# A decoder on one core: the recurrent unit's norm and gates in one block, the cross attention's last batch in three parts, and constants of the self attention loaded ahead

## The chip, the cores and the metric

One core of a Trainium2 chip runs the whole program as one launch. The metric is device time in microseconds: the median of the timed runs. Of the kernel before there are three runs, with a median of 2008.52 us (2007.10 to 2011.79).

## The reference

Two layers of a decoder on x of 2048 rows (8 batches of 256) by 512 columns, in float32. Each part is added to x, and each part but the second operands sees x through a layer norm over the 512 columns:

```python
x = x + _L0_attn_ref(_layernorm(x), ...)      # recurrent unit: two 512x512 products, sigmoid, a linear scan along time
x = x + _L0_xattn_ref(_layernorm(x), ctx, mask, mask, ...)   # 16 heads; channels of x are the 256 rows, t and s the 512 columns
x = x + _L0_ffn_ref(_layernorm(x), ...)       # mixture of 8 experts, 2 a token
x = x + _L1_attn_ref(_layernorm(x), ...)      # self attention, 16 heads of 32
x = x + _L1_xattn_ref(_layernorm(x), ctx, ctx)
x = x + _L1_ffn_ref(_layernorm(x), ...)       # mixture of 16 experts and a shared one
```

In the recurrent unit alpha = exp(-8 softplus(forget) sigmoid(x Wg + bg)), beta = sqrt(1 - alpha^2 + 1e-6), and h_t = alpha_t h_(t-1) + beta_t sigmoid(x Wi + bi) x_t. In the cross attention the softmax's sums are over s, and the result is multiplied with the mask.

## The kernel before

The program is written engine by engine: each stage opens a block in which every engine has its own list of instructions, with semaphores between them. Nothing is planned by a tool; the order on each engine is the order in the source. A stage ends when all engines have ended, its semaphores are cleared and all engines meet at a barrier. SP (the sync engine) issues most transfers, in order, on one queue; ScalarE and POOL issue a few on queues of their own.

**Recurrent unit (`rg_lru`, L219).** `normalized_transpose` (L83) is a stage of its own. SP loads the identity and x in four lots of four tiles (a tile is 128 rows by 512), and then the six constants and weights (L253). VectorE takes statistics of lot i+1 (L152, L157), then normalizes lot i (L169); POOL makes the reciprocal root (L182, L185); TensorE transposes each tile (L198), and ScalarE moves it from one of two PSUM banks to `xT` (L214). Only when all 16 tiles are through and the stage has ended does the second block open. There ScalarE halves the biases and takes |lambda| and exp (L321 to L326), VectorE computes `decay` in a chain of small instructions that each wait for the one before (L370 to L381), and TensorE computes the gates of one step (256 tokens) in four chunks of 16 matmuls (L294). Two steps of gates run ahead, then a loop does gates and the transposes back (L304). ScalarE's `gate` (L334, L336, L340) and `step` (L349) and VectorE's squares, scan and sum (L386 to L411) follow.

**Cross attention (`cross_attend`, L762).** Eight batches of four groups of four heads. For each group TensorE computes the scores twice: once for the maxima (L932), three groups ahead, once with the maxima as added rows (L949); ScalarE takes exp (L1065), TensorE the values (L941), and ScalarE reads a group's sums out of PSUM into `total` (L1051). POOL splits the maxima in three bf16 parts and places them by transfers (`place_max`, L1089 to L1105). Once all four groups of a batch are read out, SP spreads the softmax's sums over 128 partitions (L852), VectorE inverts them (L1011, L1013), SP stores the inverses to DRAM (L858), reloads them spread over each head's 16 partitions (L863), POOL multiplies (`divide`, L1111) and adds x (L1117), and SP stores the batch (L845). For the last batch nothing is left to run beside that chain, and VectorE multiplies and adds (L1033, L1036).

**First mixture (`moe`, L1663).** SP loads x again from DRAM, eight pieces of two tiles (L1833, L1837; x stands with 16 rows to a partition), and behind them the router's tables (L1840, L1843). Statistics (L2117), normalization (L2129), transposes (L1910), the router's scores (L1921, L1929), and then a serial chain on VectorE that ranks and places the tokens (from L2148). SP loads three experts' weights, then the self attention's four weights (`prefetch`, L1152), and 2.5 MB of x as filler into `y_rows` (L1871). POOL gathers token rows into a ring (L2300) and tells ScalarE when a row block is ready (`tell_ready`, L2305). For each tile of 128 token slots TensorE does two products (L2002, L2010), VectorE copies the result into one of two buffers `y` (L2255), and SP stores it (L1883); after each expert SP loads the weights of the one three further on.

**Self attention (`self_attend`, L1155).** SP loads six constants (L1230, L1231). POOL gathers the two expert results of each token (L1446). In step n VectorE, after `ctx` (L1408), sums the gathered rows of tile n+2 into x (L1352), takes statistics (L1356, L1359), waits for POOL's root (L1436, L1438), and normalizes (L1361); then the bias of v (L1379), and last the sum with the dense product (L1417). TensorE transposes that normalized tile (L1243) between the transposes of `ctx` (L1294) and the dense product (L1302), which waits for ScalarE's copy `ctxT` (L1335). The next step's q (L1253) reuses the dense product's bank and waits for the sum.

## Time and profile before

| what | value |
|---|---|
| median of the runs | 2008.52 us |
| the profiled execution's own time | 2010.97 us |
| its span, first to last instruction | 2009.2 us |
| TensorE matmul busy | 1757.9 us (87%) |
| VectorE, ScalarE, POOL busy | 975.6, 650.4, 458.9 us |
| granted TensorE clock, mean | 0.936 |

The row of TensorE's busy share in 40 slices of 50 us each, and the granted clock under it, in tenths:

```profile
PE   6994958999999914999969999978979999999987
...
PEclk9996986999999956999979999989989999999989
```

A digit 9 means 90% or more. Busy time of an engine is no critical time by itself: time can only be won where the engine that sets the end of a stretch is idle, or where its work goes. The low digits in slices 1, 4 to 5, 15 to 16, 21 and 27 are stage starts and ends. A row of a timeline gives start, duration, engine, line, operation, output and inputs, and, in brackets, how long the engine had idled and what ended that. The recurrent unit fills about the first 167 us, the cross attention's two stages run to 732, the first mixture to 1020.

### The profile page before, as it was taken

The numbers are of one execution on the slowest core, as the hardware profiler recorded it, in microseconds if no ns is written. First come the engines' busy times: TensorE is split into PE (matmuls) and PEld (weight loads), VectorE is DVE, ScalarE is ACT, GpSimd is POOL, SyncE is SP. The second block draws the span as 40 slices with busy tenths as digits, with TensorE's granted clock in tenths as the row PEclk, the third lists the DMA queues.
The fourth block names the chain that finished last, engine by engine and source line by source line (L and its number), as shares of the span: only waits on it lengthen the run. The fifth ranks groups of instructions, "written<-read, shape, count | busy, mean of one in ns | idle before, by whom it ended". The sixth has DMA issues, their size and how long they took to land. (4 is left out here: it accounts for less than half of the span.)

```text
span 2009.2 us, 38201 instructions
## 1 busy us (share of the span) xinstructions
PE 1757.9 (87%) x13196; PEld 1093.2 (54%) x13196; DVE 975.6 (49%) x1878; ACT 650.4 (32%) x1181; POOL 458.9 (23%) x566
## 2 busy tenths in 40 slices
PE   6994958999999914999969999978979999999987
PEld 5882431222222213888856766743444458888866
DVE  5566977888888444222225555536654211111111
ACT  3561432777777812322211111102221012222211
POOL 1001224244444411410012122100011112332332
PEclk9996986999999956999979999989989999999989
DMA  3013899588885349643121111004251036485652
GB/s 128 11 42 144 291 289 156 95 133 130 132 132 91 43 144 328 206 152 107 45 76 41 38 47 38 31 22 153 93 195 51 21 116 188 106 237 149 170 117 37
DMA packets 141471, 237.29 MB, mean 118 GB/s; under 512 B 24096, under 2 KB 70104, under 8 KB 140752
## 3 DMA queue, kind: packets, MB, share of 16 engines
q1 hardware_dynamic: 103216, 167.49, 32.0%
q0 software_dynamic: 18784, 43.40, 9.6%
q10 hardware_dynamic: 19392, 25.43, 3.6%
q8 instruction: 40, 0.66, 0.1%
q14 instruction: 39, 0.32, 0.1%
HBM read 166.04 MB, written 69.57 MB: 117 GB/s over the span
## 5 line engine op out<-in xcount | busy, mean ns | idle before, releaser
L2002 PEld LDWEIGHTS moe_gu_ps<-moe_xsT,moe_wgu 128*128 128x128 f32 (+1 forms) x3104 | 359.2, 188 | 44.6 <-issue 43.3
L2002 PE MATMUL moe_gu_ps<-moe_xsT,moe_wgu 128*128 128x128 f32 (+1 forms) x3104 | 362.3, 276 | 4.5 <-issue 3.8
L1006 DVE TENSOR_REDUCE xatt_neg_max<-xatt_s_ps 128x1 f32<-128x512 f32 x512 | 318.6, 684 | 57.7 <-PE xatt_s_ps L932 57.3
L1065 ACT ACTIVATE xatt_probs<-xatt_s_ps 128x1024 f32<-128x1024 f32 x256 | 250.9, 1020 | 94.3 <-PE xatt_s_ps L949 94.2
L2249 DVE TENSOR_TENSOR moe_act_t<-moe_gate,moe_gu_ps 128x128 f32<-128x128 f32 (+1 forms) x194 | 55.4, 287 | 284.6 <-ACT moe_gate L2077 284.6
L2010 PE MATMUL moe_y_ps<-moe_wd,moe_act_t 128*128 128x512 f32 (+1 forms) x388 | 182.4, 601 | 6.6 <-DVE moe_act_t L2249 6.6
L2077 ACT ACTIVATE moe_gate<-moe_gu_ps 128x128 f32<-128x128 f32 (+1 forms) x194 | 53.6, 276 | 390.1 <-PE moe_gu_ps L2002 390.0
L2300 POOL DMA_INDIRECT moe_ring<-moe_xn,moe_slot_token x92 | 88.7, 965 | 184.6 <-ACT moe_xs L2066 52.6
L932 PE MATMUL xatt_s_ps<-xatt_k,xatt_q 102*128 102x512 bf16 x320 | 110.1, 386 | 1.4 <-DVE xatt_neg_max L1006 0.6
L2010 PEld LDWEIGHTS moe_y_ps<-moe_wd,moe_act_t 128*128 128x128 f32 (+1 forms) x388 | 68.6, 193 | 64.1 <-issue 38.9
L932 PE MATMUL xatt_s_ps<-stacks_k,stacks_q 102*128 102x512 bf16 x192 | 76.3, 440 | 27.4 <-DMA xatt_ident<-in_ident 24.9
L949 PE MATMUL xatt_s_ps<-xatt_q,xatt_k 105*128 105x512 bf16 x320 | 94.6, 379 | 0.8 <-ACT xatt_probs L1065 0.2
L2313 POOL DMA_INDIRECT out<-moe_y,moe_slot_row x32 | 50.8, 1587 | 176.3 <-DVE moe_y L2257 97.8
L2257 DVE TENSOR_SCALAR moe_y<-moe_y_ps,moe_slot_weight 128x512 f32 x40 | 30.0, 751 | 120.0 <-PE moe_y_ps L2010 100.5
L1952 PE MATMUL moe_gu_ps<-moe_ring,moe_wgu 128*128 128x512 f32 (+1 forms) x192 | 85.6, 606 | 1.2 <-ACTq L2051 1.2
L941 PE MATMUL xatt_out_ps<-xatt_probs,xatt_v 128*32 128x512 f32 x640 | 85.2, 604 | 0.7 <-ACT xatt_probs L1065 0.7
L932 PEld LDWEIGHTS xatt_s_ps<-xatt_k,xatt_q 102*128 102x128 bf16 x320 | 24.9, 97 | 97.4 <-DVE xatt_neg_max L1006 63.9
L1550 PE MATMUL cattn_s_ps<-cattn_xn,cattn_src 128*128 128x512 f32 x128 | 57.8, 607 | 12.2 <-DVE cattn_xn L1592 12.2
L1910 PE MATMUL moe_y_ps<-moe_ident,moe_ring 128*128 128x128 f32 x128 | 23.0, 340 | 50.6 <-DMA moe_rw<-in_moe_router 39.6
L932 PEld LDWEIGHTS xatt_s_ps<-stacks_k,stacks_q 102*128 102x128 bf16 x192 | 15.9, 99 | 93.3 <-DVE xatt_neg_max L1006 50.6
L1253 PE MATMUL sattn_q_ps<-sattn_xT,attn_wq 128*128 128x128 f32 x512 | 64.2, 286 | 0.9 <-ACT sattn_xT L1326 0.9
L1446 POOL DMA_INDIRECT sattn_result<-y_rows,attn_pos x32 | 33.9, 1061 | 134.2 <-POOLq L53 126.3
(267 smaller groups left out, 2658.0 us busy)
## 6 DMA issues: line engine op xcount, KB each, us to landing
moe_wd<-in_moe_w_down SPq DMA_DIRECT2D x24, 512.0 KB, 7.4
moe_wgu<-in_moe_w_gate SPq DMA_DIRECT2D x16, 704.0 KB, 4.8
moe_wgu<-in_moe_w_up SPq DMA_DIRECT2D x16, 704.0 KB, 6.7
y_rows<-moe_y SPq DMA_DIRECT2D x37, 256.0 KB, 2.2
v_aug<-xproj_v_out SPq DMA_DIRECT2D x8, 1024.0 KB, 5.1
moe_xn<-moe_ring ACTq DMA_DIRECT2D x8, 1024.0 KB, 7.0
k_parts<-xproj_part ACTq DMA_DIRECT2D x16, 384.0 KB, 6.4
q_parts<-xproj_part ACTq DMA_DIRECT2D x16, 384.0 KB, 3.6
```

What stands on the lines that cost most here:

```text
L932: nc.tensor.matmul(s1_ps[:, s1_bank(g, job)], q[slot][0:MAX_ROW, h, t * P:(t + 1) * P], k[slot][0:MAX_ROW, h, :], start=True, stop=True).t ...
L941: mm = nc.tensor.matmul(out_ps[at, :], v[slot][:, t, at], probs[:, 2 * (t % 2) + h // 2, h % 2], start=(t == 0), stop=(t == S_TILES - 1), ...
L949: mm = nc.tensor.matmul(s2_ps[:, pair, r], k[slot][0:DEPTH, h, t * P:(t + 1) * P], q[slot][:, h, :], start=True, stop=True)
L1006: nc.vector.tensor_reduce(neg_max[g % 2][:, j:j + 1], s1_ps[:, bank], AX.X, ALU.max, negate=True).then_inc(max_done, 1)
L1065: nc.scalar.activation(probs[:, u % 4], s2_ps[:, u % 2], ACT.Exp).then_inc(exp_done, 1)
L1253: mm = nc.tensor.matmul(out[:, m * P:(m + 1) * P], w[:, c, m * P:(m + 1) * P], xT[s][:, c], start=(c == 0), stop=(c == DC - 1))
L1550: mm = nc.tensor.matmul(s_ps[:, e], src[s][:, c, e * P:(e + 1) * P], xn[s][:, c], start=(c == 0), stop=(c == CC - 1))
L1952: mm = nc.tensor.matmul(gu_ps[0:size, 2 * (m % 2) + g], sgu[:, g, c, at:at + size], xT[:, c, b * BLK:(b + 1) * BLK], start=(c == 0), stop= ...
L2002: mm = nc.tensor.matmul(gu_ps[0:size, m, g * P:(g + 1) * P], wgu[s][:, g, c, at:at + size], xsT[:, c], start=(c == 0), stop=(c == DC - 1))
L2010: mm = nc.tensor.matmul(y_ps[:, 0], act_t[0:size, m], wd[s][0:size, m], start=(m == 0), stop=(m == FT - 1))
L2249: nc.vector.tensor_tensor(act_t[0:size, m], gate[0:size, m], gu_ps[0:size, m, P:2 * P], ALU.mult).then_inc(act_done, 1)
L2300: pool.indirect_dma_start(ring[:, at:at + D], None, xn_rows[:, :], bass.IndirectOffsetOnAxis(ap=slot_token[:, n:n + 1], axis=0)).then_inc( ...
```

## The change

Four things. (1) `normalized_transpose` is gone; norm and gates of the recurrent unit share one block, with the transposes of lots 1 to 3 between halves of the first two steps' gates, and VectorE's decay chain stands ahead of the statistics. (2) The last batch of the cross attention is divided in three parts (groups 0 and 1, group 2, group 3), each with its own sums, inverses and stores; the third part's transfers are split between SP's and ScalarE's queues. The rows of x for the first mixture are copied into SBUF by the cross attention itself: batches 0 to 4 during batch 6, batch 5 at its end, the last two batches (32 partitions) when everything is stored. The mixture waits for these four transfers and loads no x. (3) The self attention's constants are loaded together with its weights, by SP in the first mixture after expert 0's last result. (4) In the self attention the sums and statistics of a tile (`prepare`) are split from `normalize` and stand one step earlier, before the sum with the dense product; POOL's order follows.

```diff
@@ rg_lru: SP, TensorE, ScalarE, VectorE
+                load_x(0)
+                for dst, src in ((lam, forget), (bi, b_in), (bg, b_gate)):
+                    sp.dma_start(dst[:], src).then_inc(small_loaded, 16)
+                load_x(1)
+                sp.dma_start(ident[:], ident_dram).then_inc(ident_loaded, 16)
+                for k in (2, 3):
+                    load_x(k)
+                for dst, src in ((wi, w_in), (wg, w_gate)):
+                    sp.dma_start(dst[:], src.rearrange("(c p) e -> p c e", p=P)).then_inc(w_loaded, 16)
+                for k in range(4, NT // 2):
+                    load_x(k)
...
-                pe.wait_ge(w_loaded, 16 * LOADS)
+                transpose_xn(0)
+                pe.wait_ge(w_loaded, 16 * 2)
                 for i in range(2):
-                    gates(i)
+                    for half in range(2):
+                        pe.wait_ge(xT_read, LOT * (2 * i + half + 1))
+                        gates(i, range(HALF * half, HALF * (half + 1)))
+                        if 2 * i + half + 1 < LOTS:
+                            transpose_xn(2 * i + half + 1)
...
+                move_xn(0)
+                act.wait_ge(decay_done, 1)
+                for i in range(2):
+                    for half in range(2):
+                        gate(i, i, range(HALF * half, HALF * (half + 1)))
+                        if 2 * i + half + 1 < LOTS:
+                            move_xn(2 * i + half + 1)
+                root(0, 0)
...
+                statistics(0)          # after the decay chain
+                for i in range(LOTS):
+                    if i + 1 < LOTS:
+                        statistics(i + 1)
+                    normalize(i)
@@ cross_attend
+        PARTS_AT = ((0, 2), (2, 3), (3, 4))
+        def spread_part(eng, i, heads=range(GROUP)):
+            g0, g1 = PARTS_AT[i]
+            eng.wait_ge(den_set, len(PARTS_AT))
+            eng.wait_ge(out_read, 1 + GROUPS * (B - 1) + g1)
+            rows = ROW_TILE // GROUPS
+            for h in heads:
+                row = ROW_TILE * h + HD
+                eng.dma_start(den_part[i][ROW_TILE * h + rows * g0:ROW_TILE * h + rows * g1],
+                              total[1][row:row + 1, g0:g1].rearrange("p g (j c) -> p (g j) c", j=rows)).then_inc(part_sums[i], 16)
+        def store_part_inverses(eng, i): ...   # waits last_inv, stores den_part[i] to inverses[B - 1 + i]
+        def load_part_inverses(eng, i, heads=range(GROUP)): ...   # waits part_stored[i] and ratio_done, loads inv[:, g0:g1]
+        def store_part(eng, i, heads=range(GROUP)): ...   # waits part_x[i], stores x[1][:, g0:g1]
+        def next_rows(eng, p0, p1, r0=0, r1=16):
+            eng.dma_start(x_next[p0:p1, r0:r1],
+                          x_out[16 * p0:16 * p1].rearrange("(p r) t -> p r t", r=16)[:, r0:r1]).then_inc(x_here, 16)
...
+                        if known and b == B - 2 and g == 1:
+                            next_rows(sp, 0, 16 * (B - 3))
                         if g == 0:
                             spread_sums(b - 1, 1 - s)
                         if g == 1:
                             spread_inverses(b - 1)
+                    if known and b == B - 1:
+                        spread_part(sp, 0)
+                        store_part_inverses(sp, 0)
+                        load_part_inverses(sp, 0)
+                        spread_part(sp, 1)
                     if not first:
                         store_x(b - 1, 1 - s)
...
+                store_part_inverses(sp, 1)
+                spread_part(sp, 2, range(GROUP // 2))
+                load_part_inverses(sp, 1)
+                store_part(sp, 0)
+                load_part_inverses(sp, 2, range(GROUP // 2))
+                store_part(sp, 1)
+                store_part(sp, 2, range(GROUP // 2))
+                sp.wait_ge(x_stored[0], 16 * GROUP * (B // 2))
+                for i in range(len(PARTS_AT)):
+                    sp.wait_ge(part_out[i], 16 * GROUP)
+                sp.sem_inc(sp_seen, 1)
+                for r in (0, 8):
+                    next_rows(sp, 16 * (B - 2), P, r, r + 8)
...
+                invert_part(0)         # VectorE: reciprocal, times mask
+                finish_part(0)         # products with inv, sums with x
+                invert_part(1)
+                invert_part(2)
+                finish_part(1)
+                finish_part(2)
...
+                late = range(GROUP // 2, GROUP)      # ScalarE, after the last read-out
+                spread_part(act, 2, late)
+                store_part_inverses(act, 2)
+                load_part_inverses(act, 2, late)
+                store_part(act, 2, late)
@@ SelfAttendWeights
+        self.others = ((self.ident, ident_dram), (self.bqk, b_qk), (self.seen, mask_dram), (self.bv, b_v.to_broadcast([P, D])),
+                       (self.bd, b_dense.to_broadcast([P, D])),
+                       (self.kept, other_dram.unsqueeze(1).to_broadcast([P, self.HEADS_HERE, self.BLK])))
@@ moe
-                if prefetch is not None:
-                    prefetch(sp)
...
+                        if e == 0:
+                            prefetch(sp)
                         if e + WSLOTS < E:
                             load_expert(e + WSLOTS)
@@ self_attend, VectorE's step and POOL's loop
                         normalize(n + 2, s)
                     if more:
                         bias_v(n + 1, 1 - s)
+                    if not isinstance(n, int) or n + 3 < STEPS:
+                        prepare(n + 3, 1 - s)
                     dve.wait_ge(based, n + 1)
                     dve.wait_ge(d_full, n + 1)
...
                 for n in range(STEPS):
-                    if n + FIRST < STEPS:
-                        power(n + FIRST, n % 2)
-                    if n + 4 < STEPS:
-                        gather(n + 4)
                     pool.wait_ge(xn_done, n + 1)
                     pool.sem_inc(xn_seen, 1)
                     nc.gpsimd.tensor_tensor(tile(n), tile(n), bd[:], ALU.add).then_inc(based, 1)
+                    if n + 3 < STEPS:
+                        power(n + 3, (n + 1) % 2)
+                    if n + 5 < STEPS:
+                        gather(n + 5)
```

## Rows read from the trace of the kernel before

**Rows 1.** Timeline, head of the recurrent unit: start us, us, engine line operation, [idle before].

```profile
7.38 2.47 DVE L152 BATCH_NORM_STATS2 lru_ln_stats<-lru_x 128x6 f32<-128x512 f32 x4 [6.20 <-DMA lru_x<-in_x]
...
14.97 1.28 ACT L214 ACT_TABLE_LOAD   x1 [14.97 <-PE lru_ln_xT_ps L198]
...
19.08 0.60 ACT L214 ACTIVATE lru_xT<-lru_ln_xT_ps 128x512 f32 x1 [0.25 <-PE lru_ln_xT_ps L198]
...
32.74 1.96 PE L294 MATMUL lru_gates_ps<-lru_xT,lru_wi 128*128 128x256 f32 x8 [1.68 <-ACTq L319]
...
37.99 0.47 ACT L334 ACTIVATE lru_th_g<-lru_gates_ps,lru_half_bg 128x256 f32<-128x256 f32 x1 [4.72 <-DVE lru_decay L381]
...
60.44 1.89 PE L294 MATMUL lru_gates_ps<-lru_xT,lru_wi 128*128 x8
```

**Rows 2.** Windows: us, busy per engine (instructions), clock, transfer share, GB/s.

```profile
5.00:10.00 5.00, 0.00 (x0) 0.00 (x0) 2.48 (x5) 0.00 (x0) 0.00 (x0) 1.00 1.00 369
...
25.00:30.00 5.00, 3.64 (x19) 3.02 (x20) 1.46 (x4) 3.44 (x7) 0.00 (x0) 0.72 0.00 0
...
635.00:640.00 5.00, 4.81 (x29) 1.69 (x25) 4.37 (x8) 3.28 (x5) 1.60 (x5) 1.00 0.70 111
```

**Rows 3.** Timeline from the cross attention's last read-out to the routing.

```profile
707.60 2.42 SPq L852 DMA_DIRECT2D xatt_den<-xatt_total  x4
...
713.72 1.73 SPq L863 DMA_DIRECT2D xatt_inv<-inverses  x4
...
720.01 2.50 DVE L1033 TENSOR_TENSOR xatt_total<-xatt_total,xatt_inv 128x512 f32<-128x512 f32 x4 [7.88 <-DMA xatt_inv<-inverses]
...
724.94 2.67 SPq L845 DMA_DIRECT2D x<-xatt_x  x4
...
732.16 0.36 SPq L1833 DMA_DIRECT2D attn_x<-x  x1
...
735.75 1.28 DVE L2117 BATCH_NORM_STATS2 moe_stats<-attn_x 128x6 f32<-128x512 f32 x2 [2.79 <-DMA attn_x<-x]
...
742.10 1.88 DVE L2129 TENSOR_SCALAR moe_ring<-attn_x,moe_mean_var,moe_rstd 128x512 f32<-128x512 f32 x4
...
746.48 5.24 PE L1910 MATMUL moe_y_ps<-moe_ident,moe_ring 128*128 128x128 f32 x24 [39.57 <-DMA moe_rw<-in_moe_router]
...
767.91 0.29 DVE L2148 TENSOR_REDUCE moe_most<-moe_r_ps 128x16 f32<-128x128 f32 x1 [9.24 <-PE moe_r_ps L1929]
```

**Rows 4.** Timeline of POOL in the last batch but one.

```profile
637.49 0.28 POOL L1089 CAST xatt_m_part<-xatt_m_full 16x128 bf16<-16x128 f32 x1 [8.18 <-ACT xatt_m_full L1057]
...
642.30 4.54 POOL L1111 TENSOR_TENSOR xatt_total<-xatt_total,xatt_inv 128x2048 f32<-128x2048 f32 x1 [1.03 <-DMA xatt_inv<-inverses]
...
649.31 0.28 POOL L1089 CAST xatt_m_part<-xatt_m_full 16x128 bf16<-16x128 f32 x1 [2.47 <-ACT xatt_m_full L1057]
```

**Rows 5.** Timeline, first mixture: first expert's first copy, SP's stores of expert 0.

```profile
795.60 0.63 ACT L2066 ACTIVATE moe_xs<-moe_ring 128x512 f32<-128x512 f32 x1 [26.73 <-POOLq L2305]
...
807.23 23.49 SPq L1883 DMA_DIRECT2D y_rows<-moe_y  x5
```

**Rows 6.** Self attention's start: second row's sum; gathers' landing (min/median/max).

```profile
1029.17 0.75 DVE L1352 SCALAR_TENSOR_TENSOR attn_x<-sattn_result,attn_pos_weights,attn_x 128x512 f32<-128x512 f32 x1 [2.37 <-DMA sattn_result<-y_rows,attn_pos]
...
DMA to landing us min/median/max: 3.3/3.6/6.8
```

**Rows 7.** Self attention: who waited for the normalized tile; then one step's timeline.

```profile
  PE sattn_xT_ps L1243: 32.2, 15
...
1157.43 0.79 ACT L1335 ACTIVATE sattn_ctxT<-sattn_k_ps 128x128 f32<-128x128 f32 x4 [9.66 <-PE sattn_k_ps L1294]
...
1158.34 0.66 PE L1243 MATMUL sattn_xT_ps<-sattn_ident,sattn_xn 128*128 128x128 f32 x4 [0.94 <-DVE sattn_xn L1361]
...
1158.83 3.60 PE L1302 MATMUL sattn_q_ps<-attn_wd,sattn_ctxT 128*128 128x512 f32 x8
...
1162.65 0.69 DVE L1417 TENSOR_TENSOR attn_x<-attn_x,sattn_q_ps 128x512 f32 x1 [3.77 <-PE sattn_q_ps L1302]
```

More of the change, by code:

```diff
@@ L426, in _ @@
                 add(STEPS - 1)
+            @block.gpsimd
+            def _(pool):
+                pool.wait_ge(const_set, 2)
+                for i in range(LOTS):
+                    pool.wait_ge(aggr_done, LOT * (i + 1))
+                    nc.gpsimd.tensor_tensor(var_eps[:, i % 2], mean_var[:, i % 2, :, 1], eps[:], ALU.add).then_inc(eps_added, 1)
+                    pool.wait_ge(eps_added, i + 1)
+                    nc.gpsimd.tensor_tensor(rstd[:, i % 2], var_eps[:, i % 2], minus_half[:], ALU.pow).then_inc(rstd_done, 1)
 HEADS, HD = 16, 16
@@ L819, in cross_attend @@
         out_view = x_out.rearrange("(b g h d) t -> b h d g t", g=GROUPS, h=GROUP, d=HD)
+        parts_seen = [st.sem(f"parts_seen{i}") for i in range(3)]
         def by_batch(eng, body, pairs):
@@ L1021, in batch @@
                             inverse(b - 1)
+                for i in range(len(PARTS_AT)):
+                    nc.vector.memset(den_part[i][:], 1.0).then_inc(den_set, 1)
                 for m in range(AHEAD):
@@ L1420, in _ @@
                 nc.vector.memset(minus_half[:], -0.5).then_inc(consts, 1)
-                for n in range(FIRST):
-                    normalize(n, n)
-                dve.wait_ge(loaded, 16 * LOADS)
+                prepare(0, 0)
+                normalize(0, 0)
+                prepare(1, 1)
+                normalize(1, 1)
+                dve.wait_ge(weights.loaded, weights.count)
                 nc.vector.tensor_scalar(bq_scaled[:], bqk[:, 0], SCALE, None, ALU.mult).then_inc(consts, 1)
@@ L1863, in _ @@
                     load_expert(e)
-                if prefetch is not None:
-                    prefetch(sp)
                 if by_slot is not None:
-                    for i in range((A - CERTAIN + 1) // 2):
-                        sp.wait_ge(x_in_tiles[i], 16)
+                    sp.wait_ge(*x_here)
                     sp.sem_inc(seen_sp, 1)
@@ L2382, in build @@
     with Stage(nc, "attn") as st:
-        weights = SelfAttendWeights(st, *(a[f"attn_{n}"] for n in ("wq", "wk", "wv", "wd")))
         x3 = st.sb("x", [P, NT * D])
+        x3_here = st.sem("x_here")
+        with Stage(nc, "stacks") as ss:
+            stacks = Stacks(ss, range(3))
+            cross_project(nc, x1, a["ctx"], a["mask"], a["mask_cols"], a["xattn_wq"], a["xattn_bq"], a["xattn_wk"], a["xattn_bk"],
+                          a["xattn_wv"], a["xattn_bv"], q_parts, k_parts, q_mask, k_mask, v_aug, stacks)
+            cross_attend(nc, x1, a["mask_den"], q_parts, k_parts, q_mask, k_mask, v_aug, stacks, inverses, a["ident"], x2,
+                         x3[:].rearrange("p (r t) -> p r t", r=NT), x3_here)
+        weights = SelfAttendWeights(st, *(a[f"attn_{n}"] for n in ("wq", "wk", "wv", "wd", "bqk", "bv", "bd", "seen", "other")),
+                                    a["ident"])
         pos = st.sb("pos", [P, TOP, NT], I32)
```

347 lines of the change are left out of this document (148 added, 199 removed).

## The prediction, made before the changed kernel ran

> **What bounds the kernel now.** I read the page first: TensorE is busy in 87% of the span, but its row by slices has dips, and only work in those dips can go. Then the timeline across each dip that the edits touch, the windows for the rate of the transfers, and the waits by source. Four stretches matter. The recurrent unit first normalizes everything and only then starts its gates, at 32.74 us; from there TensorE runs without a gap [rows 1]. Behind the cross attention's last read-out (707.6) hangs one serial chain of small transfers and short VectorE work; the next stage starts at 732.16, its first statistics at 735.75, its first matmul at 746.48 and the routing on VectorE at 767.91 [rows 3]: TensorE has nearly nothing to do for 60 us. The experts of the first mixture then run on TensorE at an even pace of 5.8 us a tile [rows 5]. The self attention starts with a wait for two gathered rows [rows 6], and in each step TensorE waits 0.94 us for the normalized tile [rows 7].
>
> The profiled execution took 2010.97 us for a span of 2009.2, 2.45 above the median of the runs (2008.52). I sum against the span and take the difference off the median.
>
> **1. Recurrent unit: +1.6 us (a loss).** Removed: one stage end, and the wait of the gates for all four lots. But VectorE's two dozen linked small instructions for the decay now stand ahead of the statistics. Before, they cost ScalarE's 4.72 us of waiting [rows 1] beside the first gates. Now: the three small vectors lie in the queue behind half a megabyte instead of one; the statistics that began at 7.38 waited for a full megabyte, half of which is 1.4 us at 369 GB/s [rows 2], so the vectors land at 5 to 6; I take 5.3, since the first issue also comes sooner. Then a table load, 1.28, four small activations, 0.6 (the block opens at 32.74, ScalarE's wait begins at 37.99 − 4.72 = 33.27), and the chain, 4.72: the statistics begin at 11.9 instead of 7.38. From there to the last move of the first lot it took 19.68 − 7.38 − 1.28 (the table load, already paid) = 11.0 [rows 1], so the first gates can start at 22.9. The gates of steps 0 and 1 take 60.44 − 32.74 = 27.7. Between their halves lie three lots of transposes: ScalarE ends its chunk's activations, then four tiles go through two PSUM banks. Below: four moves of 0.60 = 2.4; above: the first lot as it ran, from the end of its table load (16.25) to 19.68, 3.4, and about one more for the transposes ahead of it: 4.4; I take 3.8, nearer to how it ran. Sum 22.9 + 27.7 + 11.4 = 62.0 against 60.44. From there the loop is as before (TensorE without gaps), so the 1.6 stays. Ends: −3 (short gaps, early vectors) to +5.
>
> **2. Cross attention's last batch in parts: −8.0 us at the first statistics.** Groups 0 to 2 are divided while the last one is still computed; VectorE's maxima are all done by then, and SP's queue only waits. What is left after 707.6 is the third part, half on SP's queue, half on ScalarE's. Spread, inverse and store took 713.72 − 707.60 = 6.1 [rows 3], of which four issues 2.42; with two issues a queue 1.2 less: 712.5. SP first ends the stores of part 0, four issues of 0.66, queued behind the loads of part 1 (four of 0.43, from 708.8): free at 713.3, last issue 713.7. Four loads took 720.01 − 713.72 = 6.3; the last of them 6.3 − 1.3 = 5.0 with 512 KB in flight, now 128 KB: 2.3 (between 2 and 4). So 716.0. One product and one sum instead of four: 1.3, 717.3. Two store issues, the last at 718.0, landing 2.5 later: 720.5. Only now may the last 32 partitions of the new x be read, 1 MB in two transfers. From issue to statistics the first half megabyte took 735.75 − 732.16 = 3.6, of it 1.4 data [rows 2, 3]: 2.2 fixed. The data: 2.8 us at 369 GB/s, the rate into 128 partitions; 6.6 at 159 GB/s, the rate into groups of 16 (111 GB/s at a share of 0.70, [rows 2]). I take 5.0. Statistics at 720.6 + 2.2 + 5.0 = 727.8 instead of 735.75. The stage end (SP's 727.6 to 732.16, part of it landing) now lies beside that landing. Ends: 725.5 to 731.
>
> The Trainium skill, "SBUF — State Buffer", section "Door 1: The DMA port swizzle", has a transfer's bandwidth hang on how many of 16 ports its partitions reach; partitions 96 to 127 reach 8, half the full rate, which is 5.7 us by the row's 369 GB/s and a result of 1990; with the full rate, 2.8 us, it would be 1987. The slow row into 16-partition groups agrees with it.
>
> **3. The mixture's front: −3.5 us more.** TensorE waited till 746.48 for the router's weights, queued behind 4 MB of x [rows 3]. Now it can start as soon as the first lot is normalized: VectorE began that at 742.10, 6.35 after the first statistics, TensorE about 0.5 later. From its first matmul to the routing it took 767.9 − 746.5 = 21.4, so 28.3 in all instead of 767.9 − 735.75 = 32.2: −3.9 if VectorE, whose lots were ready ahead of TensorE before, keeps up; I take −3.5 (ends −2 and −3.9). Together with term 2: −11.5 at the routing. What follows there is a serial chain on VectorE and does not change. The gathers behind it gain nothing from the emptier queues: ScalarE's first copy waited for POOL, which issues six gathers before it tells of the first [rows 5].
>
> **4. Prefetch of the self attention behind expert 0: +1.0 us.** Its ten transfers (4.85 MB) and expert 3's weights (1.5 MB) now stand on SP's queue between the stores of expert 0 and 1, at 369 GB/s 17 us. Queued behind them is the store of expert 1's first tile; y has two buffers, so the copy of its third tile, due 16.6 us after expert 0's last store, waits until about 20. The five stores of expert 0 are 5.8 apart [rows 5], and TensorE computes the next tile's first products meanwhile, so of the 3.4 I charge it 1 (an estimate). Ends: 0 and 6. The same 5.1 MB no longer stand in front of the routing, at no gain (term 3).
>
> **5. Self attention, start: −3.0 us.** The second gathered row was summed at 1029.17 after a wait; its landing was the slowest of 32 (6.8 us against a median of 3.6, [rows 6]), with the six constant loads in flight. Without them 3.2 less; I take 3.0 (ends 1.5 and 3.5). All behind it follows.
>
> **6. Self attention, steps: −7.5 us.** Sums and statistics of a tile move to the step before, so the transposes need not wait: they start 0.94 earlier. Then the dense matmul waits for ScalarE's ctxT, which ends at 1157.43 + 0.79 = 1158.22, so it starts at 1158.3 instead of 1158.83: 0.53 a step [rows 7]. There are 15 such waits, one of them the stage's start, so 14 steps: 7.5. The moved work (two sums of 0.75, statistics 0.7, aggregate 0.2, gaps: 2.9) falls behind the v bias, in front of the add, where VectorE idled 3.77; that leaves some 1.3 beside the earlier matmul. If the gathers came late there, the add would be late, and behind it the next step's q; they are issued two steps ahead. Ends: −4 (half the cover gone) and −9. The bias add on POOL and the constants cost nothing: both have whole steps of time. Memsets of the three parts (under 0.3) lie ahead of a wait for transfers.
>
> Within the last but one batch, the copy of batches 0 to 4 into x (2.6 MB) stands on SP's queue ahead of the inverse's store. At 369 GB/s that is 7 us: POOL's division at 642.30 comes some 7 us later, its next split (649.31, idle 2.47 before it, [rows 4]) about 5; the split serves TensorE two groups on, so nothing waits: 0.
>
> **Sum:** 1.6 − 8.0 − 3.5 + 1.0 − 3.0 − 7.5 = −19.4; 2008.5 − 19.4 = 1989.
>
> **Rivals.**
> A. The recurrent unit loses more: during its sparse transposes the granted clock fell to a mean of 0.72 over 25 to 30 us, that is to 1.2 GHz for part of it [rows 2]. That mean is 2.8 us at half the clock, 1.4 us of work. If each of the three gaps brings 2.8 to 5.6 us of that, 4 to 8 are lost: up to 1997. Against it: the gates keep TensorE wholly busy on both sides. 0.15.
> B. The last rows come late: the chain of part 3 isn't shorter, since SP's queue is the bottleneck and the reload takes 6.6. Terms 2 and 3 shrink to −5: 1996. For it: SP issues 18 transfers after 707. 0.15.
> C. The other side: the copy of batches 0 to 4. POOL stands in its division until the inverse comes, and its split for group 28 behind it; TensorE reaches that group some 18 us after 649.31 (an estimate: the split runs two groups ahead, and 649.31 − 637.49 = 11.8 is one). It decides where the copy takes more than some 16 us (165 GB/s); beyond, each us is paid. At 159 GB/s it is nearly free; at 60 GB/s (44 us) it costs 28: 2017, slower than before. Only the second case loses, and the rows into 128 partitions speak against it: 0.04.
> D. It doesn't do what it says for the self attention: the add becomes the last wait, term 6 falls to 0: 1997. 0.06.
>
> **Numbers.** The forecast has 0.60; its own range, from the terms' ends taken as independent, is 1983 to 1996. With A, B and D the range is 1981 to 2001. About 0.2%, 4 us, is what a measurement can tell from no change: faster by more holds for the forecast, A, B, D: 0.93; within it 0.03 (several shortfalls together); slower 0.04 (C).
>
> **What would show it.** First gates near 23 us and the loop's first at 62; the first statistics of the mixture 20 us after the last read-out instead of 28; the routing 11 to 12 us earlier relative to that read-out; no wait of the transposes in the self attention's steps and a period 0.5 us shorter; one short stall near the copy of expert 1's third tile. A routing less than 8 us earlier, a wait of TensorE for the parts of the maxima in batches 6 and 7, or gates that start after 27 us would prove me wrong.

## The result and the profile after

The changed kernel took 2007.16 us against 2011.53 (medians of 20 runs each). The ratio on record is 0.9983 of before, 95% interval 0.9976 to 0.9990, some 3.4 us faster; the medians alone differ by 4.4 (the three runs of before that stand ahead of the prediction had 2008.52). 19.4 were forecast, and 2001 was the high end of the range, so the time lies above it. The profiled execution has a span of 2004.8 us, 4.4 under before, so its stages can be compared one by one. The two rows by slices of 50 us, as for the kernel before:

```profile
PE   5993967999999935799979999978979999999987
...
PEclk9996995999999966899989999988989999999999
```

Slice 15, the cross attention's end, is fuller (3 instead of 1), but slice 17, which was full, is 7: something was won and given back within 100 us. The starts of the same work in both timelines say where (us):

| point | before | after | difference |
|---|---|---|---|
| recurrent unit, the loop's first gates | 60.44 | 63.27 | +2.8 |
| cross attention, last product with the values | 705.85 | 707.44 | +1.6 |
| first mixture, first statistics | 735.75 | 731.00 | -4.8 |
| its routing on VectorE | 767.91 | 761.63 | -6.3 |
| its first expert product | 798.09 | 787.94 | -10.2 |
| first product of expert 1 | 829.30 | 819.93 | -9.4 |
| first product of expert 2 | 852.74 | 856.62 | +3.9 |
| last copy of a result | 1016.21 | 1020.05 | +3.8 |
| self attention, first transposes | 1032.82 | 1033.18 | +0.4 |
| its first dense product | 1064.36 | 1063.05 | -1.3 |
| its last dense product | 1343.72 | 1340.08 | -3.6 |
| end of the span | 2009.2 | 2004.8 | -4.4 |

Up to the first expert product the change is 10.2 us ahead; expert 1 alone, 36.7 us long instead of 23.4, loses 13.3. The timeline there (start, us, engine, line, operation, in brackets the idle time ahead and what ended it):

```profile
821.64 0.40 SPq L1200 DMA_DIRECT2D attn_wq<-in_attn_wq  x1
...
823.36 3.69 SPq L1200 DMA_DIRECT2D attn_wd<-in_attn_wd  x1
...
826.15 0.69 DVE L2295 COPY moe_y<-moe_y_ps 128x512 f32 x1 [1.75 <-PE moe_y_ps L2049]
...
834.65 0.64 SPq L1202 DMA_DIRECT2D attn_kept<-in_attn_other  x1
...
835.33 6.82 SPq L1856 DMA_DIRECT2D moe_wgu<-in_moe_w_gate  x1
...
842.74 0.71 SPq L1859 DMA_DIRECT2D moe_wd<-in_moe_w_down  x1
...
845.11 0.69 DVE L2295 COPY moe_y<-moe_y_ps 128x512 f32 x1 [14.98 <-SPq L1918]
...
846.04 3.78 PE L2049 MATMUL moe_y_ps<-moe_wd,moe_act_t 128*128 128x512 f32 x4 [10.39 <-DVE moe_act_t L2289]
```

SP issues the ten transfers of the prefetch from 821.64 on and then expert 3's weights, the first of which holds its queue for 6.82 us; it comes back to the stores at 845. VectorE's copy at 826.15 is that of expert 1's first tile; the second was due 5.73 later, at 831.9, and ran at 845.11, released by SP's line 1918. TensorE stood idle for 10.39 us of that. In windows of that stretch (us, busy and instructions of TensorE, its weight loads, VectorE, ScalarE, POOL, then clock, transfer share, GB/s) the granted clock is at 0.50, the lower of the two levels (1.2 GHz), behind the idle time:

```profile
836.00:841.00 5.00, 0.00 (x0) 0.00 (x0) 0.00 (x0) 0.81 (x2) 0.94 (x1) 0.68 1.13 344
...
841.00:846.00 5.00, 0.00 (x0) 0.00 (x0) 0.90 (x3) 0.00 (x0) 0.00 (x0) 0.50 0.92 262
...
846.00:851.00 5.00, 4.96 (x11) 2.89 (x12) 0.88 (x2) 0.00 (x0) 0.00 (x0) 0.50 0.56 185
```

So the four matmuls at 846.04 take 3.78 us instead of 1.88, and the 32 behind them 4.61 instead of 3.73: 2.8 us, with the idle time 13.2. How much the clock adds differs: in `a4_gather_first` below, which keeps the prefetch as it is, the same four take 3.57 us and the 32 behind them 3.73.

The recurrent unit [rows 1], the cross attention's end [rows 3] and the mixture's start [rows 5] after:

```profile
5.39 0.20 ACT L220 ACTIVATE lru_half_bi<-lru_bi 128x4 f32<-128x4 f32 x1 [3.31 <-DMA lru_bg<-in_lru_b_gate]
...
10.55 0.17 DVE L298 TENSOR_SCALAR lru_decay<-lru_sp_tmp 128x4 f32<-128x4 f32 x1
...
21.39 3.75 PE L185 MATMUL lru_gates_ps<-lru_xT,lru_wi 128*128 128x256 f32 x8 [0.73 <-issue]
...
32.52 1.11 PE L176 MATMUL lru_xT_ps<-lru_ident,lru_xn 128*128 128x128 f32 x8 [1.12 <-ACT lru_xT L231]
...
34.32 2.00 PE L185 MATMUL lru_gates_ps<-lru_xT,lru_wi 128*128 128x256 f32 x8 [0.69 <-ACT lru_xT L231]
```

```profile
709.25 2.25 ACTq L802 DMA_DIRECT2D xatt_den_part<-xatt_total  x2
...
714.47 0.38 ACTq L807 DMA_DIRECT2D inverses<-xatt_den_part  x1
...
716.62 0.82 ACTq L816 DMA_DIRECT2D xatt_inv<-inverses  x2
...
719.36 0.69 DVE L1060 TENSOR_TENSOR xatt_total<-xatt_total,xatt_inv 128x512 f32<-128x512 f32 x1 [1.53 <-DMA xatt_inv<-inverses]
...
720.81 0.85 ACTq L824 DMA_DIRECT2D x<-xatt_x  x2
...
723.26 0.79 SPq L828 DMA_DIRECT2D attn_x<-x  x2
...
731.00 2.47 DVE L2157 BATCH_NORM_STATS2 moe_stats<-attn_x 128x6 f32<-128x512 f32 x4 [4.51 <-DMA attn_x<-x]
...
737.23 3.80 PE L1949 MATMUL moe_y_ps<-moe_ident,moe_ring 128*128 128x128 f32 x16 [28.73 <-DVE moe_ring L2169]
...
761.63 0.29 DVE L2188 TENSOR_REDUCE moe_most<-moe_r_ps 128x16 f32<-128x128 f32 x1 [11.32 <-PE moe_r_ps L1968]
...
782.03 1.11 POOL L2340 DMA_INDIRECT moe_ring<-moe_xn,moe_slot_token  x1 [34.35 <-DVE moe_slot_token L2302]
...
785.46 0.63 ACT L2105 ACTIVATE moe_xs<-moe_ring 128x512 f32<-128x512 f32 x1 [22.87 <-POOLq L2345]
```

ScalarE's first copy stands at 785.46, 3.43 behind POOL's first gather; before it was 7.28 behind. And one step of the self attention [rows 7]:

```profile
1138.87 3.70 PE L1342 MATMUL sattn_q_ps<-attn_wd,sattn_ctxT 128*128 128x512 f32 x8 [0.44 <-ACT sattn_ctxT L1374]
...
1142.10 1.00 POOL L1493 DMA_INDIRECT sattn_result<-y_rows,attn_pos  x1 [0.19 <-issue]
...
1142.50 1.82 PE L1312 MATMUL sattn_s_ps<-sattn_k,sattn_q 32*32 32x32 f32 x128
...
1142.79 0.69 DVE L1461 TENSOR_TENSOR attn_x<-attn_x,sattn_q_ps 128x512 f32 x1 [1.78 <-PE sattn_q_ps L1342]
...
1143.41 0.94 POOL L1493 DMA_INDIRECT sattn_result<-y_rows,attn_pos  x1 [0.30 <-issue]
...
1144.25 3.84 PE L1293 MATMUL sattn_q_ps<-sattn_xT,attn_wq 128*128 128x128 f32 x32
```

TensorE's wait for the normalized tile is gone, the dense product waits 0.44 for ScalarE's ctxT, and VectorE is free for the sum 1.78 us before the dense product ends. But the 128 small matmuls of the scores take 1.82 instead of 1.29, with two gathers of POOL beside them.

### The profile page after: what moved, and what is told of

Read it like the earlier page. It is cut to its first block and busy times, and to the rows that moved or that the text cites. A ratio compares the mean times of both kernels' runs of the same rounds, so it can differ in the third digit from the quotient of the medians.

```text
span 2004.8 us, 38116 instructions
## 1 busy us (share of the span) xinstructions
PE 1766.8 (88%) x13196; PEld 1098.0 (55%) x13196; DVE 979.4 (49%) x1885; ACT 645.9 (32%) x1179; POOL 456.6 (23%) x566
## 5 line engine op out<-in xcount | busy, mean ns | idle before, releaser
L1342 PE MATMUL sattn_q_ps<-attn_wd,sattn_ctxT 128*128 128x512 f32 x128 | 60.6, 618 | 7.9 <-ACT sattn_ctxT L1374 7.9
L949 PEld LDWEIGHTS xatt_s_ps<-stacks_k,stacks_q 102*128 102x128 bf16 x192 | 15.9, 99 | 92.5 <-DVE xatt_neg_max L1023 50.5
L2295 DVE COPY moe_y<-moe_y_ps 128x512 f32 x37 | 25.6, 692 | 81.3 <-PE moe_y_ps L2049 66.3
L185 PE MATMUL lru_gates_ps<-lru_xT,lru_wi 128*128 (+1 forms) x256 | 62.7, 389 | 2.8 <-ACT lru_xT L231 2.1
```

Of the source, the lines that this page charges most:

```text
L185: mm = nc.tensor.matmul(gates_ps[:, e, g], w[:, c, e * P:(e + 1) * P], xT[:, c, bass.ds(i * STEP, STEP)], start=(c == 0), stop=(c == DC - 1))
L949: nc.tensor.matmul(s1_ps[:, s1_bank(g, job)], q[slot][0:MAX_ROW, h, t * P:(t + 1) * P], k[slot][0:MAX_ROW, h, :], start=True, stop=True).t ...
L1342: mm = nc.tensor.matmul(d_ps[:], ctxT[:, c], wd[:, c], start=(c == 0), stop=(c == DC - 1))
```

## The experiments

All are edits of the changed kernel; ratios are to the kernel before, whose medians on their chips were 2011.6 to 2012.9 us.

**The prefetch: its place in SP's queue, or its traffic?** VectorE may copy a result into `y` only when the semaphore `y_free` has been counted up, here called the leave. SP's loop over an expert's tiles gives it when it enters an iteration:

```python
with sp.Fori(first, end) as n:
    sp.wait_ge(scattered, 16 * n + 1)
    sp.sem_inc(y_free, 1)          # the copy of tile n + 1 waits for this
```

`a1_front` loads everything where the weights were loaded before:

```diff
+                prefetch(sp)       # behind load_expert(0) to load_expert(2)
...
-                        if e == 0:
-                            prefetch(sp)
```

> Undoes the place of the prefetch alone: weights and constants of the self attention are loaded where the weights were before, behind the first three experts' weights. Theory (SP's loop gives VectorE leave to copy the next tile only when it enters the next iteration, so the copy of expert 1's second tile waits for the whole prefetch): the 13.3 us that the first mixture lost between its 6th and 10th tile are gone; the first gathers meet the 4.85 MB in the queues again and the first copy of ScalarE comes 7.3 us after POOL's first issue instead of 3.4, so 3.9 are given back: 1997.8, 0.9932 of before. Rival (it was the traffic of 6.35 MB as such, not SP's place, that held the experts): the same bytes now lie in front, TensorE waits there for its first weights or rows, and the total stays within 2 us of 2007.

Measured: 0.9940 (0.9918 to 0.9962), 2001.9 us. Expert 1 takes 23.6 us again, and the front pays, 2 us more than expected:

```profile
784.46 1.12 POOL L2340 DMA_INDIRECT moe_ring<-moe_xn,moe_slot_token  x1 [34.24 <-DVE moe_slot_token L2302]
...
791.26 0.63 ACT L2105 ACTIVATE moe_xs<-moe_ring 128x512 f32<-128x512 f32 x1 [26.24 <-POOLq L2345]
```

6.8 us from POOL's first gather to ScalarE's first copy instead of 3.43, and another 2.0 are lost until the first expert product at 795.71 (11.25 behind the first gather instead of 5.91). So the 3.9 us at the gathers in the changed kernel came from queues without the self attention's weights; why the first product is late by another 2.0 here stays open.

`a2_pieces` divides the prefetch:

```diff
-                        if e == 0:
-                            prefetch(sp)
+                        prefetch(sp, e)    # e < 4: matrix e; e == 4: the six constants
```

> One of the four weight matrices behind each of the experts 0 to 3, the six constants behind expert 4. Theory of the leave to copy: at most 1 MB + 1.5 MB behind one expert, 8.6 us at the 291 GB/s that the prefetch reached, under the 10.7 us until the second copy of the next expert is due: no stall, 13.3 us less than the changed kernel, 1994, 0.991 of before, and the first gathers keep their 3.4 us. Rival (traffic as such): the same bytes still move while experts 1 to 5 compute, so a part of the loss stays, over 4 us.

Measured: 0.9901 (0.9884 to 0.9919), 1994.0 us, the number of the theory: the whole stall is gone (expert 1 takes 23.6 us) and the gathers keep their gain (first expert product at 787.47).

`a3_e5` moves it whole (`if e == 5`):

> The whole prefetch behind expert 5 instead of 0; no expert weights follow it there. Theory of the leave to copy: 4.85 MB take 16.7 us at 291 GB/s, 6.0 more than the 10.7 us until the second copy of expert 6 is due; TensorE stalls 6 us once, near the second tile of expert 6, so the total is 7 us under the changed kernel: 2000, 0.9945 of before. Rival (traffic as such): all rows are gathered and all expert weights loaded by then, so nothing is held up: 13 us less, 1994.

Measured: 0.9908 (0.9892 to 0.9923), 1994.2 us: TensorE doesn't stall, the rival's number. SP's queue shows why the theory's size was off:

```profile
956.71 0.40 SPq L1200 DMA_DIRECT2D attn_wq<-in_attn_wq  x1
...
964.04 1.38 SPq L1202 DMA_DIRECT2D attn_kept<-in_attn_other  x1
```

The ten issues took 8.7 us (956.71 to 965.4), under the 10.2 that lie in the changed kernel between the first issue and the due copy (821.64 to 831.9); in the changed kernel the same ten took 13.7 and expert 3's three 8.1. 4.85 MB in 8.7 us would be 557 GB/s, while the windows of 5 us from 955 to 970 show 141, 392 and 380: the issues run ahead of the data, and the leave hangs on the issues, not on bytes by a rate. This run alone would suit the traffic too. `a6_pool` keeps time and traffic and takes away only SP's part:

```diff
-                        if e == 0:
-                            prefetch(sp)
...
+                        if n == 26:                # POOL, behind the 30th gather
+                            prefetch(pool)
```

> The same ten transfers of the prefetch at the same time as in the changed kernel (beside the last tiles of expert 0, ahead of the 31st gather), but issued by POOL; SP's queue holds the stores and the expert weights alone. Theory (the copy of expert 1's second tile waits for SP to come back from the prefetch, not for the traffic): no stall, about 13 us less than the changed kernel, 1994, 0.991 of before; POOL's own gathers come later, which the ring covers. Rival (the traffic of 4.85 MB beside the gathers and expert 3's weights holds the experts up): the stall stays, 2007.

Measured: 0.9926 (0.9902 to 0.9950), 1995.2 us. POOL issues the same transfers from 821.51 to 828.5, and the copy of expert 1's second tile runs on time:

```profile
821.51 0.85 POOL L1200 DMA_DIRECT2D attn_wq<-in_attn_wq  x1
...
827.24 1.23 POOL L1202 DMA_DIRECT2D attn_kept<-in_attn_other  x1
...
830.81 0.69 DVE L2293 COPY moe_y<-moe_y_ps 128x512 f32 x1 [1.75 <-PE moe_y_ps L2047]
```

Expert 1 takes 23.5 us; one copy of expert 2, at 844.54, waits 2 us for SP's leave, and TensorE's next products nearly cover it. The traffic is not the cause; the place in SP's queue is.

**The self attention: why did the scores become slower?** `a4_gather_first`:

```diff
-                    if n + 3 < STEPS:
-                        power(n + 3, (n + 1) % 2)
                     if n + 5 < STEPS:
                         gather(n + 5)
+                    if n + 3 < STEPS:
+                        power(n + 3, (n + 1) % 2)
```

> In the self attention POOL issues the gathers of a step ahead of the inverse root instead of behind it, some 2 us earlier, while TensorE runs the dense product. Theory (the 128 small matmuls of the scores take 1.76 instead of 1.22 us because POOL issues gathers beside them): they take 1.22 again, the period of a step falls from 18.96 to 18.42 in 11 steps, 5.9 us less than the changed kernel: 2001, 0.995 of before. Rival 1 (the transfers of the rows, not their issue, or VectorE's sums beside the dense product, slow them): the scores still take 1.76, no gain. Rival 2 (gathers issued beside the dense product slow that instead): its 8 matmuls take over 3.7 us, under 2 us gain.

Measured: 0.9952 (0.9939 to 0.9966), 2002.8 us, 6.2 under the changed kernel by the ratios. The scores take 1.29 again, the dense product stays at 3.70, a step at 18.42:

```profile
1139.10 1.00 POOL L1493 DMA_INDIRECT sattn_result<-y_rows,attn_pos  x1 [14.06 <-DVE attn_x L1392]
...
1140.94 1.29 PE L1312 MATMUL sattn_s_ps<-sattn_k,sattn_q 32*32 32x32 f32 x128
```

`d1_gather_ctx` puts the gathers beside the other block of small matmuls:

```diff
                     if n + 5 < STEPS:
+                        pool.wait_ge(k_full, n + 3)
                         gather(n + 5)
```

> In the self attention POOL issues the two gathers of a step when TensorE has ended the keys, so beside the other block of 128 small matmuls (probabilities by values), not beside the scores. Theory (any dense block of small matmuls is slowed while POOL issues gathers): the scores fall to 1.22 us from start to next, the block of the context rises from 1.22 to some 1.8; the step stays near 18.9 us and the total at that of the changed kernel, 2007, 0.998 of before. Rival (only the scores are sensitive, through their operands or what VectorE does beside them): both blocks take 1.22, 18.4 us a step, 2001, 0.995 of before.

Measured: 0.9972 (0.9961 to 0.9982), 2005.9 us, 18.95 us a step:

```profile
1140.99 1.29 PE L1312 MATMUL sattn_s_ps<-sattn_k,sattn_q 32*32 32x32 f32 x128
...
1149.55 1.82 PE L1325 MATMUL sattn_xT_ps<-sattn_v,sattn_probs_t 32*32 32x32 f32 x128
...
1150.46 1.00 POOL L1493 DMA_INDIRECT sattn_result<-y_rows,attn_pos  x1 [10.06 <-PE sattn_k_ps L1293]
```

Now the scores take 1.29 and the context 1.82: either block of 128 matmuls of 32x32 can pay the 0.53 us. The starts of the single matmuls in the traces show where. Each slowed block has two pauses, in which for 0.18 to 0.21 and for 0.27 to 0.28 us no matmul starts; between them the matmuls run at their usual pace. The first begins with a gather's issue (within 0.07 us), the second 0.36 us behind that. In all 11 slowed steps of the changed kernel it is the second gather's issue (in the step shown 1143.41, pauses from 1143.34 and 1143.78), in all 11 of `d1_gather_ctx` the first one's (1150.46, pauses from 1150.44 and 1150.82). In `a4_gather_first` these two moments of the second issue (1140.40 and 1140.76) fall ahead of the scores, which begin at 1140.94, and no score has a pause, though the issue lasts to 1141.36. So the loss hangs on the first 0.6 us of an issue. Why the first issue of the changed kernel (1142.10), whose later moment reaches from 1142.46 into the scores' first 0.2 us, leaves no pause there stays open. Rival 1 of the first run (the rows' transfers) falls too, since in `a4_gather_first` these transfers (issued at 1139.10, landed 3.6 us later by the median) run beside the scores, which take 1.29. From the first dense product to the last this run takes 272.15 us, 7.2 less than the kernel before.

**The recurrent unit.** `b1_decay_later` moves VectorE's chain behind `normalize(0)`:

> VectorE's decay chain stands behind the first normalized lot instead of ahead of the statistics. Theory (the chain and its wait for the three vectors set the start of the gates): statistics begin at 4 to 5 and wait for the second half megabyte, the first gates start at 16 to 17 instead of 21.4, the loop's first at 58.3 instead of 63.3; 5 us less than the changed kernel, 2002, 0.9958 of before. Rival 1 (the gates' weights, 2 MB behind 2 MB of x in the queue, land at 18 or later): 2 to 3 us less. Rival 2 (an earlier start only lengthens the stretch at half the clock): under 2 us less.

Measured: 0.9958 (0.9945 to 0.9972), 2002.0 us, the theory's number; the first gates start at 17.59 instead of 21.39, the loop's first at 59.18 instead of 63.27. Eight matmuls in between took 3.46 us instead of 2.00 (50.48, granted clock 0.55 from 50.5 to 54), so rival 2 takes a part.

**The last rows of x.** `b2_batch7`:

```diff
                 spread_part(act, 2, late)
+                act.wait_ge(x_stored[0], 16 * GROUP * (B // 2))
+                next_rows(act, 16 * (B - 2), 16 * (B - 1))
...
-                    next_rows(sp, 16 * (B - 2), P, r, r + 8)
+                    next_rows(sp, 16 * (B - 1), P, r, r + 8)
```

> The rows of the last batch but one go into partitions 96 to 111 earlier, on ScalarE's queue, so that only batch 7's half megabyte into partitions 112 to 127 is left at the end instead of 1 MB into 96 to 127, which took 7.74 us from the issue to the first statistics. Theory from the row of the transfers into 16 partitions (159 GB/s): 3.3 us of data instead of 5.5, 2.2 us earlier, 0.9972 of before. Rival by the Trainium skill, SBUF — State Buffer, section on the port swizzle: 16 neighbouring partitions reach 4 of the 16 ports, 32 reach 8, so half the data at half the rate takes as long; no gain, 0.9983.

Measured: 0.9996 (0.9987 to 1.0005); the changed kernel had 0.9983 (0.9976 to 0.9990), so no gain and rather a loss:

```profile
717.03 0.35 ACTq L828 DMA_DIRECT2D attn_x<-x  x1
...
718.63 0.37 ACTq L807 DMA_DIRECT2D inverses<-xatt_den_part  x1
...
724.86 0.84 ACTq L816 DMA_DIRECT2D xatt_inv<-inverses  x2
...
731.32 0.79 SPq L828 DMA_DIRECT2D attn_x<-x  x2
...
738.59 2.47 DVE L2159 BATCH_NORM_STATS2 moe_stats<-attn_x 128x6 f32<-128x512 f32 x4 [4.05 <-DMA attn_x<-x]
```

From the issue to the first statistics 7.27 us instead of 7.74: half the data, nearly the same time. And the rows that went early, at 717.03, stand ahead of the store of part 3's inverses on ScalarE's queue: their loads follow it by 6.2 us (718.63 to 724.86) instead of 2.15. `d4_wide` takes the same megabyte into all partitions:

```diff
-                    next_rows(sp, 16 * (B - 2), P, r, r + 8)
+                    sp.dma_start(x_next[:, 12 + r:14 + r], ...)     # r = 0, 2: 4 KB each of 128 partitions
```

> The last megabyte of x goes into all 128 partitions, 8 KB each, instead of 32 KB each into partitions 96 to 127, which are filled with the rows of x ahead of the cross attention during batch 6: the first mixture gets wrong rows and routes otherwise, so only the time from the issue of the two transfers to the first statistics is read, 7.74 us in the changed kernel. Theory (a transfer into 32 neighbouring partitions has half the rate): 2.8 us of data instead of 5.5, 5.0 in all. Rival (the time lies in the reading of rows written just before, or in the two transfers' fixed parts): over 7.

```profile
725.87 0.84 SPq L919 DMA_DIRECT2D attn_x<-x  x2
...
731.02 2.47 DVE L2161 BATCH_NORM_STATS2 moe_stats<-attn_x 128x6 f32<-128x512 f32 x4 [1.87 <-DMA attn_x<-x]
```

5.15 us. With 1 MB into 128 partitions at rate R and into 32 at R/2, the two times (5.15 and 7.74) give 2.6 us of data at the full rate, 405 GB/s, and 2.6 fixed; half a megabyte into 16 at R/4 would then take as long as the megabyte, 7.74, measured 7.27. The Trainium skill, "SBUF — State Buffer", section "Door 1: The DMA port swizzle", has it so: 32 neighbouring partitions of this range reach 8 ports of 16, 16 reach 4. Two of the three times fix R and the fixed part, the third agrees within 7%. A rate that hangs only on the bytes for each partition (8, 32 and 32 KB) would suit these three as well, with some 4.3 us fixed; but in the kernel before half a megabyte into 128 partitions was there 3.6 us after its issue [rows 3], less than that fixed part.

**Together.** `c1_together` has the pieces, the gathers first, the later decay chain and batch 6's early rows:

> Four of the edits together: the prefetch in pieces behind experts 0 to 4, the gathers of the self attention ahead of the inverse root, the decay chain behind the first normalized lot, batch 6's rows early. If they lie one behind the other on the path they add up: 13.3 + 6.0 + 5 + 2.2 under the changed kernel, 1981, 0.985 of before; without the gain of the rows 1983.

Measured: 0.9878 (0.9863 to 0.9893), 1986.9 us; 0.0028 less gained than the sum of its parts as I had them, and the early rows cost here too (6.1 us between the inverses' store and their loads). `d2_together` leaves them out:

> Three edits together: the prefetch in pieces behind experts 0 to 4, the gathers ahead of the inverse root, the decay chain behind the first normalized lot; without the early rows of batch 6, which cost 2.6 us alone. Their ratios to before, each alone, lie 0.0082, 0.0031 and 0.0025 under that of the changed kernel (0.9983); if they lie one behind the other on the path: 0.9845 of before, 1980.

Measured: 0.9858 (0.9842 to 0.9873), 1982.8 us. `d3_split` adds a finer order in the recurrent unit:

```diff
-                        gates(i, range(HALF * half, HALF * (half + 1)))
-                        if 2 * i + half + 1 < LOTS:
-                            transpose_xn(2 * i + half + 1)
+                        for e in range(HALF):
+                            gates(i, [HALF * half + e])
+                            if 2 * i + half + 1 < LOTS:
+                                transpose_xn(2 * i + half + 1, (2 * e, 2 * e + 1))
```

> As the run before it, and in the recurrent unit the four tiles of a lot are transposed two and two behind each chunk of gates, ScalarE moves them ahead of the second chunk's activations, and VectorE's decay chain stands behind the second normalized lot. Theory (the 3.96 us between two halves are two rounds through two PSUM banks behind ScalarE's activations): only 1.0 of transposes and about 1.9 of waiting are left, 1.1 less three times, 3.2 us under the run before it: 0.983 of before. Rival (TensorE then waits for the second lot to be normalized, or falls to half its clock more often): no gain or a loss.

Measured: 0.9843 (0.9830 to 0.9857), 1982.3 us. The halves lie 9.66 us apart instead of 10.97, 1.3 less each:

```profile
28.98 1.99 PE L185 MATMUL lru_gates_ps<-lru_xT,lru_wi 128*128 128x256 f32 x8 [0.74 <-ACT lru_xT L232]
...
38.65 1.99 PE L185 MATMUL lru_gates_ps<-lru_xT,lru_wi 128*128 128x256 f32 x8 [0.74 <-ACT lru_xT L232]
```

Against the run before it the difference of the totals (0.0015) is no more than their intervals. Both beat the two kernels of this study: some 29 us under before, where the change alone won 3.4.

## Why the prediction was wrong

- **Term 4, the prefetch (+1.0, ends 0 and 6): the step that failed; it measured +13.3.** I let the copy of expert 1's third tile wait, for a free buffer, with 16.6 us of cover against 20. The copy waits for a leave that SP gives from inside its loop, so the second tile's copy is the first to wait, with 10.2 us of cover; and SP was held for 23.5. TensorE's next products covered 2.8 of the 13.2 us, and its clock, at the lower level behind the idle time, cost 2.8 again. The wait stood in the code that I had read: my mistake was to ask when the buffer is free, and not which instruction says so and behind what it is queued. My range for this term left no room for a whole queue's time.
- **Term 6, the steps of the self attention (-7.5): the second step that failed; measured -2.3.** The steps of its sum hold: no wait of the transposes, a dense product that waits for ctxT, an add with 1.78 us of cover (1.3 forecast), so rival D falls. What I left out is what POOL does: its gathers follow the statistics, and these now end beside the scores. A step took 18.96 instead of the forecast 18.35 until the gathers end, then 18.42 (18.88 before). That any gain is left comes mostly from two of the last steps of before, 19.8 us long, now 18.42. There no gathers stood between POOL's root and its sum with the bias any more, the sum ran beside VectorE's normalization, and that took 1.49 us instead of 0.55:

```profile
1289.96 1.25 POOL L1464 TENSOR_TENSOR attn_x<-attn_x,sattn_bd 128x512 f32<-128x512 f32 x1
1290.01 1.49 DVE L1361 TENSOR_SCALAR sattn_xn<-attn_x,sattn_mean_var,sattn_rstd 128x512 f32 x1 [0.94 <-POOL sattn_rstd L1438]
```

In the changed kernel no normalization lies beside such a sum, and all take 0.54 to 0.61; in `d1_gather_ctx` 11 do again, and take 2.3. These 2.8 us I hadn't counted, so the 7.2 of `a4_gather_first` come near the forecast partly by luck.
- **Term 1, the recurrent unit (+1.6): measured +2.8.** The vectors were used at 5.39 (5.3), but the table load lay ahead of them, at 0.79, so the chain started earlier and the first gates at 21.39 (22.9). The gaps took 3.96 (3.8). What was missing: the first half ran 2.0 us longer, its first eight matmuls 3.75 instead of 2.00. That looks like rival A's mechanism, at the start and not in the gaps, but it isn't shown: the windows from 20 to 26 us list a granted clock of 1.00. 1.2 of the 2.8 were back at the cross attention's end, for a reason that stays open.
- **Term 2, the last batch in parts (-8.0): measured -6.4** from its own last read-out (709.25 to 731.00 is 21.75; 28.15 before). The reload took 7.74 against 7.2. The larger part lies ahead: from the last read-out to the loads of part 3's inverses it took 7.4 us (709.25 to 716.62), where I had 4.9 up to the end of the inverses' store (707.6 to 712.5). I had let two issues a queue save 1.2, but ScalarE's two alone took 2.25, and SP's came at 710.63, behind the store of part 1's inverses; and between part 3's store and its loads lie 2.15 us, before 1.57. For the data the half rate by the Trainium skill, "SBUF — State Buffer", section "Door 1: The DMA port swizzle", was the better value; by the prediction's 5.7 us of data in place of 5.0 the reload would be an estimated 7.9. The range held it.
- **Term 3, the mixture's front (-3.5): -1.5 at the routing**, since TensorE now waits for VectorE's lots (24.4 us from its first transpose to the routing instead of 21.4), **and -3.9 at the gathers, which I had put at nothing.** I read ScalarE's wait for POOL as POOL's six issues; it was the landing of the first gathers behind 4 MB of weights: after, the copy ran ahead of the fourth issue, and with the load back in front it came late again (`a1_front`). Together -5.4, so at the first expert product the sum was nearly as forecast (-10.2 against -9.9) by luck, by errors against each other.
- **Term 5, the start of the self attention (-3.0): -3.5.** VectorE waited 0.56 us for the second row instead of 2.37 [rows 6].
- **What no term had:** +0.8 in expert 0 (its first 32 products took 6.44 us instead of 5.70), -1.7 between the self attention's first transposes and its first dense product (there the first 32 products took 5.75 instead of 6.77), and -0.8 behind its last dense product.
- **Rivals.** B came in part (terms 2 and 3): the routing came 7.9 us earlier relative to the last read-out, 52.4 behind it instead of 60.3, under the 8 that I had named as a sign of being wrong. C did not: between 600 and 700 us TensorE is as busy as before (98.88 and 98.87 us), so the copy of batches 0 to 4 costs nothing. The loss had the form of C, one queue held by a bulk transfer that something small stands behind, in another place.

## What to carry to other kernels

Ahead of moving a bulk transfer, list every semaphore that the issuing queue itself gives, not only the transfers behind it: the leave of a loop is delayed by the whole issue time, which is longer behind a bulk transfer (here 8.1 us for expert 3's three issues, 1.8 in the kernel before). Divide such a prefetch to fit the slack of one iteration, or give it to a queue that gives no leave. And when one engine's work moves, look at what the others' work now lies beside: here 0.53 us a step went to gathers that are harmless when issued 1.4 us earlier in the step (`a4_gather_first`).

## What the hardware showed that I had not expected

- A block of 128 matmuls of 32x32 takes 1.82 instead of 1.29 us when the first 0.6 us of an indirect gather's issue on POOL fall into it, in either place: 22 of 22 such blocks have the two pauses, of about 0.2 us at the issue's start and 0.27 us from 0.36 behind it. Larger matmuls show no such loss: 8 of 128x512 take 3.70 with gathers beside them in `a4_gather_first` and in steps without gathers, and 32 of 128x128 in the first mixture 3.73, with a gather's issue beside them (825.76 in the changed kernel) or none (966.72 in `a3_e5`). What the pauses are stays open.
- One issue on SP's queue can hold it for 6.82 us, and ten issues of the same 4.85 MB took 8.7 us late in the mixture with POOL idle (`a3_e5`), 13.7 in the changed kernel with gathers beside them and 14.4 in `a1_front` behind three experts' weights.
- VectorE's normalization of 128x512 takes 0.54 to 0.61 us where no sum of POOL's lies beside it. In the kernel before it took 1.49 when POOL's sum (1.25 us) started 0.05 us ahead of it, in `d1_gather_ctx` 2.3 where POOL's sum started 0.7 us into it; in both it ended 0.3 us behind that sum.
